# Transposing the head maxima behind the score products of a half step, into another PSUM bank

## What was changed

The transposition goes into `pvt_bank`, columns 256 to 319, in place of a piece of `s1_bank`. TensorE issues it behind `s2` and `s1` of its step, ahead of `s2_shift`; ScalarE copies it out behind `before`. Waits change with the place: `s1` no longer waits for the copy of the maxima, `s2_shift` waits for it in the place of `s2`, the transposition waits for the copy of the weighted values of two batches earlier, and `pv` waits for the copy of the maxima. The filler products of the first step write another part of `pvt_bank`.

```diff
-        hmax_bank = s1_bank[:, 512:576].bitcast(BF16)
+        hmax_bank = pvt_bank[:, 256:320].bitcast(BF16)
...
 (ScalarE, step)
+                    if not scores_first:
+                        before()
                     if n % 2 == 1 and has_c and g1 < NG:
                         hmax_out(g1, j1)
-                    if not scores_first:
-                        before()
                     if has_c:
                         exps(g, n // 2, n % 2 * 2)
...
 (TensorE, keep_awake)
-                    pe.matmul(pvt_bank[:, 2 * S:3 * S], ident[:, :], ident[:, :], start=True, stop=True)
+                    pe.matmul(pvt_bank[:, 3 * S:4 * S], ident[:, :], ident[:, :], start=True, stop=True)
 (s1)
-                if u == 1 and later(G * g + j, 1):
-                    pe.wait_ge(s["hmax_t_ready"], G * g + j)
 (s2)
-                if u == 0:
-                    pe.wait_ge(s["hmax_t_ready"], G * g + j + 1)
 (s2_shift)
+                if u == 0:
+                    pe.wait_ge(s["hmax_t_ready"], G * g + j + 1)
 (hmax_rows)
                 pe.wait_ge(s["hmax_split"], n + 1)
+                if n >= 2:
+                    pe.wait_ge(s["pvt_ready"], n - 1)
 (pv)
+                if u == 0:
+                    pe.wait_ge(s["hmax_t_ready"], min(n + 2, B))
 (TensorE, step)
-                    if has_c and u == 2 and g1 < NG:
-                        hmax_rows(g1, j1)
                     if not scores_first:
                         before()
...
                     if has_c and g2 < NG:
                         for w in (2 - u, 3 - u):
                             s1(g2, j2, w)
+                    if has_c and u == 2 and g1 < NG:
+                        hmax_rows(g1, j1)
                     if has_c:
                         s2_shift(g, j, u)
                         s2_shift(g, j, u + 1)
```

## The program it belongs to

```python
def _L0_xattn_ref(query, key, value, Wq, bq, Wk, bk, Wv, bv):
    ...
    scores = jnp.einsum('bhqd,bhkd->bhqk', Q, K) / jnp.sqrt(jnp.asarray(HD, Q.dtype))
    weights = jax.nn.softmax(scores, axis=-1)
    out = jnp.einsum('bhqk,bhkd->bhqd', weights, V)
    return out.transpose(0, 2, 1, 3).reshape(B, S, H * HD)
...
x = x + _L0_attn_ref(_layernorm(x, axis=-1), ...)
x = x + _L0_xattn_ref(_layernorm(x, axis=-1), ctx_1024, ctx_1024, ...)
x = x + _L0_ffn_ref(_layernorm(x, axis=-1), ...)
```

## Where the time went without the edit

| | before |
|---|---|
| median of 3 runs | 413.94 us (413.67 to 415.89) |
| profiled execution, its own time | 413.87 us |
| profiled execution, span | 412.1 us |
| granted TensorE clock, mean | 0.957 |
| busy: PE / DVE / ACT / POOL | 87% / 73% / 57% / 49% |
| chain that ended last, by engine | PE 53%, DVE 29%, issue 9%, ACT 5% |
| transpositions of the maxima, first and last | 49.5 us and 292.8 us, 32 in all |

### Its profile

How to read it: one execution, slowest core, us unless ns; L and a number is a source line. 1 busy time by engine, 2 the same in 40 slices (tenths; PEclk the granted TensorE clock), 3 DMA queues, 4 the chain that set the end, 5 groups by cost and what they waited for, 6 DMA issues and landing times.

```text
span 412.1 us, 11655 instructions
## 1 busy us (share of the span) xinstructions
PE 356.6 (87%) x3567; PEld 254.0 (62%) x3567; DVE 302.6 (73%) x1226; ACT 236.1 (57%) x527; POOL 201.2 (49%) x356
## 2 busy tenths in 40 slices
PE   5988999799989999999998889879968769999980
PEld 4766746455645555655555555545648668999980
DVE  6799866978997997997798767565556666666660
ACT  1465455765965966866756654533615456777740
POOL 4788400402711591681590593741767565444441
PEclk9799999999999999999999999996966999999996
DMA  5112202242412332232111131000131245333310
GB/s 135 52 26 73 59 8 50 62 115 51 120 34 50 78 93 65 54 116 63 25 45 36 26 100 36 30 25 2 53 92 41 84 144 148 109 91 92 96 40 0
DMA packets 30157, 26.98 MB, mean 65 GB/s; under 512 B 5891, under 2 KB 25479, under 8 KB 30096
## 3 DMA queue, kind: packets, MB, share of 16 engines
q1 hardware_dynamic: 26016, 19.59, 18.7%
q0 software_dynamic: 2784, 6.37, 4.5%
q10 hardware_dynamic: 1296, 0.28, 0.4%
HBM read 14.73 MB, written 8.01 MB: 55 GB/s over the span
## 4 chain that ended last, share of the span: by engine, by line
PE 53%; DVE 29%; issue 9%; ACT 5%; DVEq 2%; POOL 1%; ACTq 0%; POOLq 0%
PE s_bank L1566 13%; DVE neg_hmax L999 9%; PE s_bank L421 6%; PE pvt_bank L435 4%; PE pvt_bank L1591 3%; DVE self_room L991 3%; PE self_bank L435 3%; PE self_bank L1799 3%; PE cross_bank L1523 2%; DVE best L985 2%; PE cross_bank L1628 2%; DVE stats L661 2%; PE cross_bank L1655 2%; PE self_bank L1523 2%; PE s_bank L1571 2%
## 5 line engine op out<-in xcount | busy, mean ns | idle before, releaser
L999 DVE TENSOR_REDUCE neg_hmax<-s_bank 128x4 f32<-128x512 f32 x128 | 82.4, 684 | 41.0 <-PE s_bank L1553 40.5
L1309 ACT ACTIVATE weights<-s_bank 128x512 f32<-128x512 f32 x128 | 69.2, 592 | 64.4 <-PE s_bank L1571 64.4
L1553 PE MATMUL s_bank<-k_room,q_room 32*128 32x512 f32 x256 | 87.7, 645 | 0.2 <-DVE neg_hmax L999 0.2
L1566 PE MATMUL s_bank<-q_room,k_room 32*128 32x512 f32 x256 | 76.7, 646 | 0.0
L507 POOL DMA_INDIRECT out<-x_in,k_room x39 | 37.9, 972 | 40.0 <-DVE x_in L469 38.8
L785 POOL TENSOR_TENSOR x<-x_bv,attended 128x128 f32<-128x128 f32 x32 | 14.5, 454 | 74.9 <-DVE attended L1026 74.9
L421 PE MATMUL s_bank<-k_room,self_room 128*128 128x128 f32 x312 | 42.9, 283 | 0.0
L454 DVE TENSOR_TENSOR q_room<-s_bank,b_cols 128x512 f32<-128x512 f32 x39 | 27.0, 692 | 21.1 <-PE s_bank L421 16.3
L1591 PE MATMUL pvt_bank<-weights,xv 128*32 128x128 f32 x1024 | 42.3, 285 | 0.0
L421 PEld LDWEIGHTS s_bank<-k_room,self_room 128*128 128x128 f32 x312 | 39.6, 199 | 0.0
L796 POOL DMA_INDIRECT routed_rows<-pay,slot x32 | 33.0, 1031 | 12.2 <-issue 7.7
(11 more groups left out here) (215 smaller groups left out, 747.8 us busy)
## 6 DMA issues: line engine op xcount, KB each, us to landing
k_room<-routed_rows SPq DMA_DIRECT2D x39, 130.0 KB, 2.1
w<-in_w SPq DMA_DIRECT2D x16, 256.0 KB, 3.8
x_in<-in_x SPq DMA_DIRECT2D x8, 256.0 KB, 3.0
ctx_in<-in_ctx SPq DMA_DIRECT2D x8, 256.0 KB, 3.0
k_room<-k_room SPq DMA_DIRECT2D x128, 16.0 KB
q_room<-q_room SPq DMA_DIRECT2D x112, 16.0 KB
routed_rows<-blank SPq DMA_DIRECT2D x9, 130.0 KB
out<-x_in,k_room POOLq DMA_INDIRECT x39, 2.3
```

The costliest lines, as they stand in the source:

```text
L999: dve.tensor_reduce(neg_hmax[:, first:first + 4], bank.rearrange("p (h k) -> p h k", k=S), AX.X, ALU.max, negate=True).then_inc(s["s1_max" ...
L1309: act.activation(weights[:, u, :], s2_bank[:, (u % 2) * GS:(u % 2 + 1) * GS], ACT.Exp, scale=HEAD_SCALE).then_inc(s["s2_exp"], 1)
L1553: pe.matmul(s1_bank[:, (u % 2) * GS:(u % 2 + 1) * GS], natural(q_nat, g, j, strip(u)), masked(k_masked, K_RING, g, j, strip(u)), start=Tru ...
L1566: pe.matmul(s2_bank[:, (u % 2) * GS:(u % 2 + 1) * GS], natural(k_nat, g, j, u), masked(q_masked, Q_RING, g, j, u), start=True, stop=False)
```

## Timing with the edit

Run time went down by 2.8%.

| | before | after |
|---|---|---|
| median, 10 runs each | 413.8 us (410.81 to 419.22) | 401.31 us (400.59 to 403.52) |
| ratio after / before | | 0.9715, 95% interval 0.9679 to 0.9752 |
| profiled execution, span | 412.1 us | 400.2 us |
| granted TensorE clock, mean | 0.957 | 0.969 |
| transposition of the maxima, first and last | 49.5 and 292.8 us | 51.1 and 282.7 us |

The kernel became 12.5 us faster by the medians and about 11.8 us by the ratio; 7 us were forecast, and the lower end of the range, 401 us, held the time by 0.3 us. The medians take in all runs, while the ratios and their intervals leave out those in a slower state, which some executions fall into.

What follows compares the result with a forecast made beforehand. TensorE's queue order and VectorE together were taken to bound the cross-attention section. Half of 17.2 us idle time, less about 2 us for later exponentials, gave 7 us gain: 407 us, range 401 to 412.5 us.

Steps and rivals of the forecast that it cites:

- The mechanism: Cross-attention, every second step: score products go ahead of the wait for the split, starting about 0.6 us sooner; transposition falls behind them.
- The sum: Whole kernel: half of TensorE's 17.2 us idle ahead of the transposition, less about 2 us for later exponentials: 7 us gained.
- Half of the stillness: TensorE ahead of the transposition, 25 of 32 batches: half of the 17.2 us idle time counted as gain.
- VectorE as the limit: Cross-attention: where VectorE is the limit, idle time only moves; VectorE waits 40.5 us for query-side products, where gain can land.
- The price of the later copy: ScalarE: the copy of the maxima, 0.28 us, comes just ahead of the exponentials; about 2 us taken off the gain.
- The way to slower: Exponentials 0.28 us later in 32 batches, TensorE held behind ScalarE (3.5 us), VectorE taking all gain: near 420 us; slower 0.08.

## Review

### Why the prediction was right, and one term too small

**The main cause.** The kernel became faster because TensorE no longer stops for the split of the head maxima. In the kernel before, the transposition stood ahead of score products that don't need it, and TensorE stood still there for 17.2 us; in the kernel after it stands behind them, the split is made while they run, and 0.4 us are left. With the last ten transpositions alone put back to the head, the kernel took 410.55 us in place of 401.31 us; with the first 22 alone put back, 405.59 us. The old stillness came back with each: 8.2 us and 8.8 us in its stretch.

**What came back with it.** Both times the old bank came back too, and with it a wait that the prediction left out: the second query-side product may not start before ScalarE has copied the maxima. The profile's list of waits doesn't show it, since TensorE has other products in work, but the timeline of the kernel before does, in the step whose copy runs from 203.65 to 203.93 us (L1566 are the key-side products, L1553 the query-side ones, each in two halves, L1607 the next work behind the shifts):

```profile
203.48 0.70 PE L1566 MATMUL s_bank<-q_room,k_room 32*128 32x512 f32 x2
203.49 0.69 PE L1553 MATMUL s_bank<-k_room,q_room 32*128 32x512 f32 x1
...
204.07 0.66 PE L1553 MATMUL s_bank<-k_room,q_room 32*128 32x512 f32 x1
...
205.09 0.33 PE L1607 MATMUL att_bank<-ident,pvt 128*128 128x128 f32 x1
```

Three of the four products start by 203.49 us, the fourth at 204.07 us, 0.14 us after the copy, and the four take 1.68 us in place of 1.14 us. It is so in 24 of the 31 steps that have them. What the other bank is worth by lifting this wait no run shows by itself. On TensorE it shortened next to nothing: from the transposition at 203.32 us to the next work behind the shifts at 205.09 us are 1.77 us, and in the same step of the kernel after, from the first product at 201.33 us to that work at 203.06 us, 1.73 us. Over 30 steps this stretch took about 52 us before and about 54 us after, since in half of them the products now start one behind another. So what TensorE gained is the stillness ahead of it. VectorE's wait for the query-side products fell by 4.3 us, and how much of that is the bank's stays open.

How the split is hidden shows best where it is slow. For batch 29 it takes 1.4 us in both kernels, where it takes about 0.4 us in most. The timeline of the kernel before, then of the kernel after:

```profile
274.97 0.77 DVE L1012 CAST hmax_parts<-neg_hmax 128x16 bf16<-128x16 f32 x1
275.77 0.62 DVE L1014 TENSOR_TENSOR hmax_parts<-neg_hmax,hmax_parts 128x16 bf16<-128x16 f32 x1
...
276.45 0.23 PE L1579 MATMUL s_bank<-ident_bf,hmax_parts 128*128 128x128 bf16 x1 [2.06 <-DVE hmax_parts L1014]
```
```profile
268.63 0.80 DVE L1012 CAST hmax_parts<-neg_hmax 128x16 bf16<-128x16 f32 x1
...
269.47 0.62 DVE L1014 TENSOR_TENSOR hmax_parts<-neg_hmax,hmax_parts 128x16 bf16<-128x16 f32 x1
...
270.15 0.23 PE L1579 MATMUL pvt_bank<-ident_bf,hmax_parts 128*128 128x128 bf16 x1 [0.37 <-DVE hmax_parts L1014]
```

The brackets are TensorE's idle time ahead of the transposition: 2.06 us became 0.37 us, since the score products ran meanwhile.

For batch 28 it was otherwise, and by luck. There the split itself became short, 1.94 us before and 0.39 us after. Its first half in the kernel before, with what GpSimd did beside it, and then in the kernel after:

```profile
266.66 1.73 DVE L1012 CAST hmax_parts<-neg_hmax 128x16 bf16<-128x16 f32 x1
267.29 1.05 POOL L900 TENSOR_TENSOR pay<-feats,rstd 128x512 f32<-128x512 f32 x1
```
```profile
262.18 0.17 DVE L1012 CAST hmax_parts<-neg_hmax 128x16 bf16<-128x16 f32 x1
...
263.46 1.06 POOL L900 TENSOR_TENSOR pay<-feats,rstd 128x512 f32<-128x512 f32 x1
```

The two no longer met, and the 1.58 us that TensorE had waited went with that too, which the prediction didn't foresee; with the last ten transpositions put back they met again, and TensorE waited 1.60 us. That GpSimd's work held the cast up is read from these times alone.

**The mechanism was right**, and the products start as early as was said: in the step shown above the first of them began 0.69 us behind the start of the split and now begins 0.06 us ahead of it, where about 0.6 us was said. The sum was the weak point. It took half of the 17.2 us, on the ground that VectorE would be the limit, and took off 2 us for later exponentials: 7 us, where 12.5 us were measured. That the range still held the time, by 0.3 us, owes much to its width.

- *Half of the stillness* was too little, because the halves of the section differ. By the start of an instruction that every batch has once, the profiled gain up to batch 20 was 2.45 us, from about 8.8 us of stillness; from there to batch 31 it was 10.1 us from 8.4 us, and some 2.8 us of that are the clock, below. The prediction used one share for both, although VectorE's busy time (35.16 us of 40 against 24.02 us) told them apart. That the emptier VectorE is the reason is argued from these busy times; no run isolates it.
- *VectorE as the limit* was the wrong reason for the small early gain. VectorE's share of the chain that ended last fell from 29% to 8%, so it doesn't hold the kernel after. What took the early gain back is read from TensorE's waits for ScalarE between 60 and 225 us in the kernel after, for the attention products, the copy of the maxima and the copy of the keys:

```profile
PE cross_bank L1657 <- ACT self_room L1300: 2.1, 5, 0.5
PE pvt_bank L1593 <- ACT hmax_t L1300: 1.7, 4, 0.4
...
PE cross_bank L1630 <- ACT k_room L1302: 1.3, 5, 0.3
```

  These are 5.1 us, where the list of the kernel before has none of the three in that stretch; no run took them away, so that they are the whole of it is not shown.
- *The price of the later copy* was put at 2 us, at the exponentials. They do start later: on the mean of 30 steps 1.98 us behind the step's first score product, in place of 1.74 us. On TensorE the copy shows as a wait of 2.6 us ahead of the weighted-value products, in five batches. That this is near 2 us is chance, since the term was worked out for another place.
- *What was left out* is the clock. Right after the waits of 1.58 and 2.06 us in the kernel before, TensorE's granted clock fell to 0.53 between 280 and 285 us, near its lower level of 1.2 GHz; in the kernel after it was 1.00 there. With idle products in those two waits and nothing else changed the clock stayed at 1.00, and that kernel's trace ran 2.8 us ahead from there on. Its time, 412.56 us, is not clear of that of the kernel before (ratio 0.9928 to 1.0023), so the clock's share is shown for the profiled execution alone. Nor does every such wait bring a fall: near 115 us TensorE waited 0.92 us in the kernel before and kept 1.00, and 0.93 us in the kernel with the first 22 put back, whose clock was 0.67 between 115 and 120 us. The Trainium skill, "TensorE: Matmul & The Clock Gate", Part 1, says that the clock is set by how busy the engine has lately been; the trace agrees in kind, with 0.53 after the stillness and 1.00 without it.
- *The way to slower* had the exponentials delayed by 0.28 us in all batches and the gain lost to VectorE, near 420 us. The delay came, about 0.24 us a step; the loss did not.

An estimate from the two profiles and the run with idle products adds up to the gain: 16.8 us of stillness gone, 6.1 us of new waits for ScalarE over the whole span, 1.8 us more for the products with transposition and shifts, and 2.8 us of clock, which makes 11.7 us beside 11.9 us between the spans. Smaller waits are left out of it, so the closeness is in part luck.

**Why the place matters so much.** Of the places tried, only the one behind all four score products brought the gain. With the transposition between the key-side and the query-side pair, in the old bank, the kernel took 459.79 us. With one idle product there in the kernel after, and the transposition left at its new place, it took 431.04 us in one run: about 1 us for each of 30 separations. The four products lie on different strips of 32 partitions, and in these traces all four run beside each other when they are issued side by side, 1.14 us for all, and take 1.13 us for each two when a product on all 128 rows stands between the pairs. The other bank makes the new place possible, since the old piece of `s1_bank` is overwritten by the last of the four.

### What to carry to other kernels

When an engine that works in order stops for a small helper result, issue what doesn't need that result ahead of the wait; here such stillness was worth most in the stretch where no other engine was full, so size it stretch by stretch and not by one share. Then look for the waits that take its place, here for ScalarE's copies, and for waits that no list shows because the engine has other work beside them. Before putting an instruction between others, see whether they overlap in the trace: a product put between the two pairs here cost about 1 us per batch.

### What the runs showed of the hardware

- Two pairs of products of 32 rows by 512 columns took 1.14 us side by side and 1.13 us each when one product on all 128 rows, itself 0.23 us, stood between them. The Trainium skill, "TensorEngine Tiling (Array Packing)", Key Properties, says that tiles run in parallel and that a change of the tiling mode drains the engine; the numbers fit both, though they don't tell a drain from a product that fills all rows.
- In the kernel before, TensorE stood still for 1.58 us ahead of 268.65 us and for 2.06 us ahead of 276.45 us; the granted clock was then 0.53 between 280 and 285 us. With idle products in these two places it was 1.00.
- A cast of 128x16 that takes 0.17 us in most batches took 1.73 us in the kernel before while GpSimd worked on a 128x512 tile beside it.
